# Attention on one core: another written-out order of TensorE's work, with 39 row maxima ahead in place of 38

### Which function is being tuned?

```python
xn = layernorm(x)                                   # x: (4, 2048, 256)
q, k, v = split(heads(xn @ w_qkv))                  # 16 heads of 16
scores = einsum('...hqd,...hkd->...hqk', q, k) / sqrt(256)
scores = where(tri(2048), scores, -1e30)
attn = softmax(scores, axis=-1)
out = einsum('...hqk,...hkd->...qhd', attn, v) @ w_o
x = x + out + moe(xn, gate_w, gate_up_proj, down_proj)
```

### Which lines change?

Only the strings and two of the starting points change; the set of matmuls is the same. The first string begins with unit 39 in place of 38, and with the value product of step 37 at column 128 in place of step 36 at column 256. The four t stand in the same steps (4, 19, 26 and 32). The unit that ends chunk 3 (unit 71) moves from the first u of step 18 to the last u of step 18; those that end chunks 2, 0 and 1 stay in steps 1, 21 and 29.

```diff
@@ -100,48 +100,48 @@
 
 
 PLAN = [
-    "ub01u2bu3",
+    "0u12bu3",
     "0aa1u23aau",
-    "012ub3u",
-    "01b23",
-    "0u1a23ubt",
+    "012uc3",
+    "01uaa23",
+    "0u1u23bt",
     "01a2uu3aa",
+    "012udu3",
+    "0bu12b3u",
+    "0b1u2b3",
+    "0ub1u2b3u",
+    "01bu23",
+    "0b1u23u",
+    "012c3u",
+    "0a12u3aau",
     "012ud3u",
-    "0b1u2b3u",
-    "0b1u2b3",
-    "0ub1u2b3",
+    "01u2b3u",
+    "0b12ub3u",
+    "01bu23c",
+    "01uaa23u",
+    "0c1u23ubt",
+    "01bu23u",
+    "0cu123uada",
+    "0u1u23cu",
+    "012a3u",
+    "01bu23bau",
+    "012uc3u",
+    "01au23ct",
+    "01u2u3aa",
+    "01u2b3u",
+    "0a1u2bu3",
+    "0bu12b3u",
+    "0b1u2a3u",
+    "0bu123act",
+    "01uau23bu",
+    "01ba23u",
+    "0cu1u23bu",
+    "01bu23cu",
+    "012uab3",
     "0u1b23u",
-    "0a1u23a",
-    "0u12b3u",
-    "0aa1u23uaa",
-    "01u2d3u",
-    "01ud23u",
-    "0c1u2a3u",
-    "0b1u2b3u",
-    "0b1u2b3u",
-    "01au23cat",
-    "01u2ub3",
-    "0uaa1u23c",
-    "0u1u23d",
-    "01u2u3",
-    "01c23ubau",
-    "012uc3",
-    "0u1au23ct",
-    "01uu2aa3",
-    "0u1c23u",
-    "0b1u2b3u",
-    "01ub2u3",
-    "0b1u2a3u",
-    "0b1u23act",
-    "01u2uab3u",
-    "01bu23c",
-    "01uaau23",
-    "0uc1u2a3u",
-    "0c12u3b",
-    "0u12b3",
-    "0u1b23",
+    "0c1u2a3",
 ]
-UNIT_AT, SHIFT_AT, VALUE_AT = 38, 2, (36, 256)
+UNIT_AT, SHIFT_AT, VALUE_AT = 39, 2, (37, 128)
 EVAC_AT = [(5, 0), (13, 0), (24, 0), (1, -1)]
 
 
```

### What does the profiler show before the change?

One profiled execution on the slowest core, in us unless ns is written; L12 is line 12 of the kernel. 1 busy time (PEld: TensorE's weight loads), 2 busy tenths in 40 slices (PEclk: granted clock), 3 DMA queues, 4 the chain that ended last, 5 costly groups with the idle time before them and its releaser, 6 DMA issues. The chain is left out here.

```text
span 1997.8 us, 55532 instructions
## 1 busy us (share of the span) xinstructions
PE 1888.3 (95%) x21036; PEld 941.2 (47%) x21037; DVE 1589.0 (80%) x1892; ACT 1542.7 (77%) x3285; POOL 781.4 (39%) x1140
## 2 busy tenths in 40 slices
PE   6997799999999999999999999899999979999997
PEld 3554233334333333333433333788788853343433
DVE  7775999999999999999999998343334339999994
ACT  4664298899899989999989898555455659999984
POOL 4443123131634435244362644233333444334340
PEclk9998599999999999999999999899999989999999
DMA  5886335221441414414244241656564435626242
GB/s 176 257 256 164 74 128 167 103 42 24 115 90 50 108 42 105 87 50 100 48 110 88 63 108 39 211 169 195 175 209 143 122 82 146 155 88 172 76 131 85
DMA packets 166539, 237.39 MB, mean 119 GB/s; under 512 B 22473, under 2 KB 121046, under 8 KB 166292
## 3 DMA queue, kind: packets, MB, share of 16 engines
q1 hardware_dynamic: 147652, 180.82, 34.9%
q0 software_dynamic: 13056, 33.71, 4.7%
q10 hardware_dynamic: 5584, 19.42, 2.5%
HBM read 131.36 MB, written 103.82 MB: 118 GB/s over the span
## 5 line engine op out<-in xcount | busy, mean ns | idle before, releaser
L1629 ACT ACTIVATE prob<-pS 128x512 f32<-128x512 f32 (+3 forms) x2560 | 1175.6, 537 | 132.7 <-PE pS L1698 111.6
L1428 DVE TENSOR_REDUCE part_max<-pM 128x2 f32<-128x1024 f32 (+1 forms) x1024 | 1150.7, 1184 | 74.2 <-PE pM L1670 51.8
L1715 PE MATMUL pO<-prob,v_op 128*32 128x128 f32 (+3 forms) x9344 | 677.3, 377 | 8.6 <-POOL prob L1372 6.8
L1698 PE MATMUL pS<-q_op,k_op 50*128 50x512 f16 (+3 forms) x2560 | 646.5, 354 | 3.1 <-ACT prob L1629 1.6
L1670 PE MATMUL pM<-k_op,q_op 48*128 48x512 f16 (+3 forms) x2560 | 555.3, 359 | 35.3 <-DVE part_max L1428 14.9
L1698 PEld LDWEIGHTS pS<-q_op,k_op 50*128 50x128 f16 x2560 | 185.1, 93 | 443.3 <-ACT prob L1629 375.7
L1372 POOL TENSOR_SCALAR_AFFINE_SELECT prob<-prob 128x512 f32<-128x512 f32 x256 | 162.7, 637 | 443.9 <-ACT prob L1629 442.7
L1715 PEld LDWEIGHTS pO<-prob,v_op 128*32 128x32 f32 x9344 | 198.0, 108 | 283.8 <-issue 202.9
L2045 PE MATMUL pGU<-xgT,v_low 128*128 128x256 f16 x1728 | 204.7, 276 | 6.6 <-issue 4.2
L1670 PEld LDWEIGHTS pM<-k_op,q_op 48*128 48x128 f16 x2560 | 137.5, 94 | 110.9 <-DVE part_max L1428 56.2
L2045 PEld LDWEIGHTS pGU<-xgT,v_low 128*128 x1728 | 168.6, 99 | 38.1 <-issue 10.6
(11 more groups left out here) (179 smaller groups left out, 1442.1 us busy)
## 6 DMA issues: line engine op xcount, KB each, us to landing
slot_d<-clear ACTq DMA_DIRECT2D x36, 516.0 KB, 2.7
split_d<-parts SPq DMA_DIRECT2D x64, 256.0 KB, 2.6
rows<-xn_d SPq DMA_DIRECT2D x64, 256.0 KB
v_low<-y_d SPq DMA_DIRECT2D x32, 512.0 KB, 6.2
q_op<-split_d SPq DMA_DIRECT2D x96, 128.0 KB, 4.7
k_op<-split_d SPq DMA_DIRECT2D x96, 128.0 KB, 7.5
rows<-slot_d SPq DMA_DIRECT2D x36, 258.0 KB
xg<-slot_d SPq DMA_DIRECT2D x36, 258.0 KB, 2.8
```

What stands on the lines that cost most here:

```text
L1428: nc.vector.tensor_reduce(part_max[c % 2][:, :, pairs[0], qt % QT, slot], pM[bank][:, :, 0:w], AX.X, ALU.max).then_inc(bank_read[bank], 1)
L1629: nc.scalar.activation(prob[s % RING][:, h, w0:CH], pS[score_bank(GH * s + h)][:, w0:CH], ACT.Exp, scale=kappa).then_inc(exp_done, 1)
L1698: nc.tensor.matmul(pS[score_bank(GH * s + h)][:, w0:CH], k_op[u][rows, i, kt * P:(kt + 1) * P], q_op[u][rows, i, c * CH + w0:(c + 1) * CH] ...
L1715: last = nc.tensor.matmul(pO[h * VW:(h + 1) * VW, w0:w1], v_op[u][:, kt, h, :], prob[s % RING][:, h, w0:w1], start=kt == 0 and w0 == 0, st ...
```

### How long did it take before?

| | before |
|---|---|
| median of 3 runs | 1998.92 us (1997.19 to 1999.82) |
| the profiled execution | 1999.52 us, span 1997.8 us |
| TensorE (PE) busy | 1888.3 us, 95% |
| VectorE (DVE) busy | 1589.0 us, 80% |
| ScalarE (ACT) busy | 1542.7 us, 77% |
| GpSimd (POOL) busy | 781.4 us, 39% |
| reduction of the maxima, 128x1024 (L1428) | 1024 times, mean 1184 ns |
| mean granted TensorE clock | 0.973 |

### Faster or slower?

New time over old: 1.0054, so slower.

| | before | after |
|---|---|---|
| median | 1999.37 us (4 runs, 1997.19 to 2000.25) | 2010.67 us (4 runs, 2007.56 to 2011.74) |
| ratio | | 1.0054, 95% interval 1.0039 to 1.0069 |
| the profiled execution | 1999.52 us, span 1997.8 us | 2010.04 us, span 2008.3 us |

The account below looks back on a forecast made before the run. VectorE, with TensorE just behind, was taken to set the attention's period; 0.3 us more VectorE idle in each of 16 periods added 5 us to 1998.9, about 2003 us, range 1982 to 2018 us.

Parts of the forecast that it names:

- VectorE sets the period: Attention: VectorE busy 77.65 of 82.30 us a period, TensorE just behind; the change can only alter VectorE's idle 4.65 us.
- TensorE waits longer ahead of the transpose: Chunk 3's transpose, step 19: TensorE has less to do after the fold, so its 0.70 us wait for GpSimd grows.
- A value piece ahead of the next unit: Behind chunk 3's transpose: the next unit stands behind "01b", not "01"; with the longer wait, 0.3 us VectorE idle a period.
- The term of the sum: Chunk 3's transpose: 0.3 us of further VectorE idle a period, an estimate; 16 x 0.3 = 5 us.
- work drawn off there would be done elsewhere: Chunk 3's transpose: some work drawn off is done elsewhere, given as why 0.3 us a period is an estimate.
- Step 24, left as it is in the forecast: Value piece waits 1.18 us for GpSimd's mask, VectorE idles 1.27 us; piece keeps its place, so no change.
- The rest of the order was taken as neutral: Scores side by side help TensorE, not VectorE; one more unit in the opening costs 1.2 us, returned at the end.
- The alternative of a faster kernel: Evenly spread units close half of both VectorE gaps, 22 us, giving 1977 us; faster by over 0.2% had chance 0.35.
- the two gaps: VectorE's idle 1.46 us at chunk 3's transpose and 1.27 us at step 24's mask, each period.
- The direction: Whole kernel: slower, about 2003 us from 1998.9; chances slower 0.41, faster by over 0.2% 0.35, within 0.2% 0.24.

### Why was the prediction right in direction and range, and too small in size?

**The main cause.** A unit is one set of row maxima: TensorE writes it to one of two PSUM banks and VectorE reduces it. VectorE does the 72 units of a group, whose time is called a period here, in the same sequence in both kernels; they are counted from 0, and from 72 on they belong to the next group. Behind the last unit of chunk 3 (unit 71) VectorE folds the maxima together, GpSimd splits the result and TensorE transposes it into shift rows; by then VectorE has no unit left to read. The new order does more of the value product behind that transpose, in steps 20 and 21, and some of it ahead of the first unit. In a period in which GpSimd is free, 11 pieces of 128 columns in place of 7 stand between the transpose and the unit that opens step 22 (unit 78), which starts 5.92 us behind the transpose in place of 5.09. Most of these 0.83 us come with one piece: with only the value piece b of step 20 moved ahead of the first unit, the order of before, still with 7 pieces, took 5.73 us. Since the transpose itself came 0.33 us earlier, VectorE stood 0.34 us behind at unit 80. Over all 16 periods VectorE lost 17.1 us from unit 71 to unit 76 and 10.1 us in all, of a span that grew 10.5 us.

With the strings of steps 15 to 24 alone put back, this stretch is again as before to 0.01 us in such a period, and the kernel took 2004.5 us against 1998.8 before. So the block holds about half of the 11.3 us, a rough share. That in the new order it is the amount of work behind the transpose together with its place, and not one letter, rests on six edits of the changed order, moving a unit or value pieces, of which none gained anything: with b put behind the first unit there, or ahead of the transpose, VectorE waited for the pieces that follow, and unit 78 came 6.29 or 5.92 us behind the transpose. A run with the changed order's units and only 7 pieces behind the transpose also lost time elsewhere, so the two parts are not separated cleanly. A second cause stands beside it: in periods 3 and 5 TensorE's granted clock fell at the transpose (below). The two together lost 4.4 us more than twice the loss of period 9, which has the same second split and no fall.

**VectorE sets the period: right.** In the order of before with b alone moved ahead of the first unit, no work was added, and VectorE came 0.67 us late at that unit. In period 2, where nothing later gave it back, 0.57 us of this were still missing at unit 111. In the stretch itself VectorE waits for TensorE, so both are on the path there. TensorE's busy share does not tell which order holds VectorE up: from the transpose to unit 78 TensorE is busy 5.90 of 5.90 us after and 5.10 of 5.10 us before. The Trainium skill's page "Perfetto Trace Analysis", section "Per-engine timelines", says that the end of a matmul is estimated by the profiler and not observed; no run here can show that.

**TensorE waits longer ahead of the transpose: right where GpSimd splits weights twice, and half for the reason given.** In period 9 the wait grew from 0.70 to 1.70 us and VectorE's gap from 1.46 to 2.51. The reason given was that TensorE has less to do ahead of the transpose. This made half of the growth: TensorE reached the transpose 9.62 us behind unit 65 in place of 10.11. The other half was not foreseen: GpSimd's last split of the shift, which stood behind a split of weights, ended 11.21 us behind unit 65 in place of 10.71. The place of unit 71 does not explain this. It stands later in the strings, yet VectorE reached the fold 0.16 us earlier (8.07 us behind unit 65 in place of 8.23). And with steps 15 to 24 put back, GpSimd's split still ended late (11.45 us in period 9). Why GpSimd ran later against VectorE stays open. With unit 71 alone moved back the kernel took 2010.7 us, no less than with the whole change: the wait fell to 0.82 us, and most periods without a second split lost 0.3 us more each.

**A value piece ahead of the next unit ("behind 01b in place of 01"): the right place, mis-sized.** In the order of before, moving this piece alone put the unit 1.51 us behind the transpose in place of 0.84. The term of the sum, for this and the longer wait together, was 0.3 us a period, 5 us in all; units 71 to 76 cost 0.62 us in most periods, 1.4 to 1.6 us in periods 9 to 11, and 4.0 and 3.4 us in periods 3 and 5. The forecast held that work drawn off there would be done elsewhere; between unit 65 and the transpose stand 18 pieces of 128 columns in place of 21, and more of them were done behind the same transpose.

**Step 24, left as it is in the forecast: wrong.** There a piece of the value product waits for a mask of GpSimd, and the forecast put the change at nothing. The piece that waited 1.18 us for GpSimd's mask waited 0.44 us after (period 9), and VectorE's gap fell from 1.27 to 0.61 us, because TensorE came to it 1.2 us later (21.8 us behind unit 65 in place of 20.6) and the mask only 0.5 us later (22.2 in place of 21.7). Units 80 to 84 returned 4.3 us over all periods. The order of before with b alone moved ahead of the unit shows the same return, 4.4 us: the move cost 0.67 us at its place in nearly every period without a second split, but the kernel only 3.9 us (ratio 1.0017, 1.0007 to 1.0026).

**The rest of the order was taken as neutral: wrong by a little.** Outside steps 15 to 24 the new strings cost 0.2 to 0.3 us in most periods in VectorE's units, mostly where a value piece of 384 columns stands ahead of a unit in step 35 (a gap of 0.16 us that before does not have).

**The clock was not foreseen.** In periods 3 and 5 TensorE waited 1.76 and 1.75 us ahead of the transpose, and at its end the granted clock fell to 0.50 (1.2 GHz) for 6.8 us; from the transpose to the next unit took 2.45 us in place of the 1.50 of period 9, and units 71 to 76 cost 1.9 to 2.5 us more than there. The order of before had waits of 1.31 us and less at this place and no fall there; that the wait brought the fall is not shown. The Trainium skill's page "TensorE: Matmul & The Clock Gate", section "HAM oscillation — how this bites in real kernels", tells of matmuls that start at the lower clock behind a wait, again in each turn of a loop; the trace agrees in kind, with a clock of 0.50 behind the wait in two of the five periods with a long one.

**The alternative of a faster kernel**, in which evenly spread units close half of the two gaps for 22 us, did not come (its 1977 us lay below the stated range of 1982 to 2018 us): in period 9 one of the gaps shrank by half, the other grew by seven tenths.

**What was luck.** The direction was reasoned: the place that was named did cost time. That the loss came to 11.3 us, and not further from the forecast 5, is in part luck, since terms that it did not hold were of either sign: beside the 17.1 us lost in units 71 to 76, of which two falls of the clock made about 4.4, 4.3 us came back in step 24.

### What carries over to other kernels?

Where one engine sets the pace and drains at a fixed point (here a transpose that must wait for its own result to come back), what the feeding engine does just behind that point is on the path, whatever its busy share says: count the work between that point and the next two or three items, not only the item next to it. Compare two orders by the start of the same item on the engine that sets the period; step lengths read from another engine (here ScalarE's exponentials in period 9, whose step 21 grew 0.8 us and whose step 24 shrank 1.0 us) are shifted and come back in part a few steps later. A string that places an instruction later does not make it later in time.

### What did the runs show of the hardware that was not expected?

TensorE's granted clock fell from 2.4 to 1.2 GHz in the midst of the attention, in which TensorE is busy 946.5 of 960 us (from 240 to 1200 us of the changed kernel). In the runs of this study a fall of 3.4 or 6.8 us was seen behind waits at the transpose of 1.04 to 2.10 us, but not behind every such wait: 1.79 us in period 3 of the changed order with the first unit put ahead of b had none, and 1.70 us in period 9 of the changed order had none. So the same wait can come with a fall or without one. Whether the same order loses such a stretch in one execution and not in another is not shown, as each order has one profiled execution; the mean granted clock of the runs points that way. The changed kernel had 0.975 in its run of 2007.56 us and 0.969 to 0.971 in those of 2010.04 to 2011.74 us, and the changed order with the unit of step 21 put ahead of c 0.972 in its runs of 2013.27 and 2015.08 us and 0.967 in those of 2021.08 and 2021.26 us.
